# Two attentions of a decoder: quartered score products, whole projections, another division of the copies and another order of work

**Trace summary.** How to read it: one execution, slowest core, us unless ns; L and a number is a source line. 1 busy time by engine, 2 the same in 40 slices (tenths; PEclk the granted TensorE clock), 3 DMA queues, 4 the chain that set the end, 5 groups by cost and what they waited for, 6 DMA issues and landing times.

```text
span 2780.7 us, 96475 instructions
## 1 busy us (share of the span) xinstructions
PE 2494.5 (90%) x35786; PEld 1945.8 (70%) x35786; DVE 2249.6 (81%) x5791; ACT 2001.3 (72%) x3815; POOL 778.1 (28%) x917
## 2 busy tenths in 40 slices
PE   2999992785899999999799999899889999999999
PEld 1666661554788888888666666566678888888887
DVE  6999989787899999999577777678777777777776
ACT  1777763455799999999466666578767777777776
POOL 0444430004566666666233333111130000000000
PEclk9999995785899999999899999889969999999999
DMA  5000000000000000000200000011101111111111
GB/s 173 1 0 0 0 1 15 1 0 2 2 0 0 0 0 0 0 0 0 63 1 0 0 0 0 9 39 43 31 26 47 56 51 57 49 57 49 57 49 50
DMA packets 56803, 64.77 MB, mean 23 GB/s; under 512 B 7696, under 2 KB 35088, under 8 KB 56592
## 3 DMA queue, kind: packets, MB, share of 16 engines
q1 hardware_dynamic: 56720, 63.65, 7.6%
HBM read 59.17 MB, written 4.46 MB: 23 GB/s over the span
## 4 chain that ended last, share of the span: by engine, by line
PE 72%; DVE 16%; issue 8%; ACT 1%; DVEq 1%; POOL 0%; DMA 0%; ACTq 0%; POOLq 0%; SPq 0%
PE ps L918 8%; PE ps L945 5%; PE ps L960 4%; PE ps L1188 4%; PE ps L1190 4%; PE ps L1189 4%; PE ps L1166 4%; PE ps L1168 4%; PE ps L1167 4%; PE ps L932 3%; PE ps L973 3%; PE ps L1085 2%; DVE work L1639 2%; DVE work L1640 2%; DVE work L1646 2%
## 5 line engine op out<-in xcount | busy, mean ns | idle before, releaser
L498 POOL TENSOR_TENSOR work<-work,consts_sb 128x1024 f32<-128x1024 f32 x128 | 247.5, 1933 | 558.5 <-ACT work L621 522.0
L1097 PE MATMUL ps<-work 32*32 32x32 f32 x16384 | 249.8, 225 | 41.8 <-DVE work L1594 29.0
L1097 PEld LDWEIGHTS ps<-work 32*32 32x32 f32 x16384 | 242.5, 145 | 56.2 <-issue 56.0
L918 PE MATMUL ps<-work 128*128 128x512 f32 x512 | 261.3, 612 | 3.2 <-issue 0.4
L1774 DVE TENSOR_TENSOR h_low<-consts_sb,h_up 128x1024 fp32r<-128x1024 f32 x128 | 158.3, 1237 | 110.1 <-ACT h_up L827 109.9
L1166 PE MATMUL ps<-a_low,w_up 128*128 128x512 f32 x512 | 202.9, 396 | 1.3 <-DVE a_low L1749 0.9
L1188 PE MATMUL ps<-h_low,d_up 128*128 128x512 f32 x512 | 199.9, 390 | 2.3 <-DVE h_low L1774 2.3
L1774 DVE TENSOR_TENSOR h_low<-small_w,h_up 128x1024 fp32r<-128x1024 f32 x128 | 158.8, 1241 | 51.7 <-ACT h_up L827 51.5
L1168 PE MATMUL ps<-a_up,w_low 128*128 128x512 f32 x512 | 200.1, 391 | 0.0
L1167 PE MATMUL ps<-a_up,w_up 128*128 128x512 f32 x512 | 200.0, 391 | 0.0
L1189 PE MATMUL ps<-h_up,d_up 128*128 128x512 f32 x512 | 199.4, 390 | 0.0
(11 more groups left out here) (261 smaller groups left out, 6577.0 us busy)
## 6 DMA issues: line engine op xcount, KB each, us to landing
gates_spread<-gate_rows SPq DMA_DIRECT2D x128, 256.0 KB, 3.1
ctxT_all<-in_ctxT SPq DMA_DIRECT2D x1, 4096.0 KB, 12.7
work<-in_ctx SPq DMA_DIRECT2D x64, 64.0 KB, 1.8
work<-in_ctxT SPq DMA_DIRECT2D x64, 64.0 KB, 1.8
out<-x_all SPq DMA_DIRECT2D x16, 256.0 KB, 3.5
big<-in_up SPq DMA_DIRECT2D x1, 2048.0 KB, 9.1
consts_sb<-in_consts SPq DMA_DIRECT2D x1, 936.0 KB
w<-in_key_inT SPq DMA_DIRECT2D x1, 512.0 KB, 3.7
```

The source lines that it names most:

```text
L498: pool.tensor_tensor(KX[:, u].rearrange("p g (h k) -> p g h k", h=PER_SET), KC[:, u].unsqueeze(2).to_broadcast([P, SETS, PER_SET, SEQ]), o ...
L918: pe.matmul(ps[:, g, :], QB[:, u, g, :], KX[:, u, g, :], start=not causal, stop=True).then_inc(s_done, 1)
L1097: ins = pe.matmul(psW[rows, n // 16, :, n % 16], XT[rows, T.u, :, n], YT[rows, T.u, :, n], start=True, stop=True)
```

**Starting point.**

- time, median of 3 runs: 2780.47 us (2778.98 to 2781.19)
- span of the profiled execution: 2780.7 us
- busy: TensorE, VectorE, ScalarE, GpSimd: 90%, 81%, 72%, 28%
- chain that ended last: TensorE, VectorE, issue: 72%, 16%, 8%
- first attention, 100 to 300 us: busy TensorE: 197.7 us at the full clock
- VectorE, row maxima of one bank, 128x512 (L1398), same stretch: 74 took 47.3 us of busy time, 680 ns each
- VectorE, row maxima subtracted (L1408): 74 took 47.3 us, 680 ns each
- VectorE, value bias added (L1385), two a tile: 279 ns each
- VectorE, reciprocal of the head sums (L1417): 257 ns each
- ScalarE, copies of queries (L633, four a tile) and keys (L621, two): 306 and 312 ns each
- TensorE, transpose of a 128x128 tile (L869), in the chain: 0.26 us

**Task.**

```python
# layer 0 (layer 1: plain linear maps with biases, 16 key heads)
xn = rmsnorm(layernorm(x)); xq = round(xn * 127 / max|xn|) / (127 / max|xn|)
q, k, v = xq @ wq.T + bq, xq @ wk.T + bk, xq @ wv.T + bv
sim = einsum('bghnd,bhsd->bghns', q, k) / sqrt(8)
out = einsum('bghns,bhsd->bghnd', softmax(sim), v)
# layer 1
scores = einsum('bhqd,bhkd->bhqk', Q, K) / sqrt(8) + slopes * (k - q), -inf where k > q
out = einsum('bhqk,bhkd->bhqd', softmax(scores), V); x = x + out @ o_w.T + o_b
```

**Patch.** The scores of a tile become four products of 64 rows, 64 columns of queries and 512 columns of keys (set of heads x sequence) in place of two of 128 rows whose left operand was half zeros. For that the queries and keys are projected by one 128-column product each instead of four narrow ones, and copied by one ScalarE instruction each. ScalarE instead of VectorE places the values; the value bias comes in by a product with a row of ones (first attention) or is added, projected, to the turned output (second). In the first attention ScalarE does the first scaling of the rows. The PSUM regions, the waits and the order and lags of the steps are new.

```diff
-        QB = carve(2 * SETS * P).rearrange("p (u g c) -> p u g c", u=2, g=SETS)
+        QT = carve(2 * P).rearrange("p (u c) -> p u c", u=2)
...
-        psQ = bank(4, 2 * P, SETS * SEQ).rearrange("p (g c) -> p g c", g=SETS)
-        psKc = bank(5, 0, SETS * SEQ).rearrange("p (g c) -> p g c", g=SETS)
+        psQ = dict(attn0=bank(5, 0), attn1=bank(4, P))
+        psK = dict(attn0=bank(5, P), attn1=bank(5, 0))
+        psOT1 = bank(5, P)
...
 ScalarE
-                    for g in range(SETS):
-                        ins = act.activation(KC[:, T.u, g, :], psKc[:, g, :], ACT.Identity, bias=bk_s[:, g:g + 1])
+                    act.activation(KC[:, T.u].rearrange("p b k -> p (b k)"), psK[name], ACT.Identity, bias=bk_s[:, 0:1]).then_inc(kc_ready, 1)
...
-                    for g in range(SETS):
-                        for b in range(2):
-                            part = slice(SEQ * b, SEQ * b + SEQ)
-                            ins = act.activation(QB[part, T.u, g, part], psQ[part, g, :], ACT.Identity, bias=bq_s[part, g:g + 1])
+                    act.activation(QT[:, T.u, :], psQ[name], ACT.Identity, bias=bq_s[:, 0:1]).then_inc(qb_ready, 1)
...
+            def copy_v(base):
+                    for h in range(2):
+                        part = slice(SEQ * h, SEQ * h + SEQ)
+                        ins = act.activation(VBp[part, T.u, :, :, h, 0:DH], psV[part, :].rearrange("p (b i d) -> p b i d", b=2, i=PAIRS), ACT.Copy)
+            def turned_output(T):
+                act.activation(OT[:, T.u, :], psOT1, ACT.Identity, bias=sc[:, 30:31]).then_inc(oT_ready, 1)
+            def scaled_rows(T):
+                need(act, aT_raw, T.before(2, NORM["attn0"]))
+                act.activation(xn[:, T.u, :], xs[:, T.t, :], ACT.Identity, scale=tile_col(s_in[:, 0, :], T), bias=tile_col(less_mean_q[:, :], T))\
+                    .then_inc(pre_ready, 1)
...
-            staggered(nc, act, NT, [(1, copy_aT(NORM["attn0"], v_done, b0)), (4, copy_probsT(b0, 0)), (1, copy_k(b0)),
-                                    (4, copy_probsT(b0, 1)), (1, copy_q(b0)), (3, exps(b0))])
+            staggered(nc, act, NT, [(6, copy_probsT(b0, 1)), (5, exps(b0)), (2, copy_aT(NORM["attn0"], v_done, b0)), (0, scaled_rows),
+                                    (3, copy_q("attn0")), (4, copy_v(b0)), (2, copy_k("attn0")), (5, copy_probsT(b0, 0))])
...
-            staggered(nc, act, NT, [(1, copy_aT(NORM["attn1"], v_done, b1)), (4, copy_probsT(b1, 0)), (5, copy_oT(OUTT["attn1"])),
-                                    (1, copy_k(b1)), (4, copy_probsT(b1, 1)), (1, copy_q(b1)), (3, exps(b1))])
+            staggered(nc, act, NT, [(3, copy_probsT(b1, 1)), (0, copy_aT(NORM["attn1"], v_done, b1)), (5, turned_output), (2, exps(b1)),
+                                    (0, copy_k("attn1")), (0, copy_q("attn1")), (1, copy_v(b1)), (2, copy_probsT(b1, 0))])
...
 TensorE
-                    for g in range(SETS):
-                        for b in range(2):
-                            part = slice(SEQ * b, SEQ * b + SEQ)
-                            ins = pe.matmul(psKc[part, g, :], w[:, SEQ * g:SEQ * g + SEQ], aT[:, T.u, part], start=True, stop=True)
-                    ins.then_inc(k_done, 1)
+                    pe.matmul(psK[name], w, aT[:, T.u, :], start=True, stop=True).then_inc(k_done, 1)
...
+                    if name == "attn0":
+                        pe.wait_ge(kc_ready, T.now(base))
+                    pe.matmul(psQ[name], w, aT[:, T.u, :], start=True, stop=True).then_inc(q_done, 1)
...
+                    if bias is not None:
+                        for h in range(2):
+                            side = slice(SEQ * h, SEQ * h + SEQ)
+                            pe.matmul(psV[side, :], ones[SEQ * h:SEQ * h + 1, 0:SEQ], bias[SEQ * h:SEQ * h + 1, :], start=True, stop=False)
...
-                    need(pe, less_max, T.step(SETS, g + 1 - SETS, base))
+                    need(pe, less_max, T.step(SETS, 0, base))
+                    pe.sem_inc(pe_seen, 1)
                     if causal:
-                        pe.matmul(ps[:, g, :], maskq_b[0:MASK_ROWS, :], maskk_b[0:MASK_ROWS, g, :], start=True, stop=False)
-                    pe.matmul(ps[:, g, :], QB[:, u, g, :], KX[:, u, g, :], start=not causal, stop=True).then_inc(s_done, 1)
+                        for g in range(SETS):
+                            pe.matmul(ps[:, g, :], maskq_b[0:MASK_ROWS, :], maskk_b[0:MASK_ROWS, g, :], start=True, stop=False)
+                    for g in range(SETS):
+                        for b in range(2):
+                            rows, part = slice(SEQ * g, SEQ * g + SEQ), slice(SEQ * b, SEQ * b + SEQ)
+                            ins = pe.matmul(ps[part, g, :], QT[rows, u, part], KX[rows, u, b, :], start=not causal, stop=True)
+                    ins.then_inc(s_done, 1)
...
-            staggered(nc, pe, NT, [(3, scores(b0, False, 0)), (3, scores(b0, False, 1)), (3, project_v(b0, small[:, WV0, :], None)), (1, transposed_beside_q(b0, n0)),
-                                   (4, probsT(b0, 0)), (1, project_k(b0, n0, wk0_s)), (4, probsT(b0, 1)),
-                                   (1, project_q(b0, wq0_s, None)), (4, values_of_pairs(b0))])
+            staggered(nc, pe, NT, [(0, transposed_beside_q("attn0", n0)), (2, project_v("attn0", n0, small[:, WV0, :], R("bv0"))),
+                                   (1, project_q("attn0", n0, wq0_s)), (4, values_of_pairs(b0)), (3, probsT(b0, 0)),
+                                   (0, project_k("attn0", n0, wk0_s)), (3, probsT(b0, 1)), (1, scores(b0, False))])
...
-                (3, scores(b1, True, 0)), (3, scores(b1, True, 1)), (3, project_v(b1, small[:, WV1, :], PROJ["attn1"])), (1, transposed_beside_q(b1, n1)),
-                (4, probsT(b1, 0)), (5, outputT(b1, n1)), (1, project_k(b1, n1, wk1_s)), (4, probsT(b1, 1)),
-                (1, project_q(b1, wq1_s, OUTT["attn1"])), (4, values_of_pairs(b1)),
-                (5, out_project(oT_ready, OUTT["attn1"], PROJ["attn1"], lambda u: OT[:, u, :], small[:, WO1, :],
-                                (vb_ready, 2, b1)))])
+                (7, out_project(oT_ready, OUTT["attn1"], PROJ["attn1"], lambda u: OT[:, u, :], small[:, WO1, :], (vb_ready, 4, b1))),
+                (4, values_of_pairs(b1)), (2, project_v("attn1", n1, small[:, WV1, :], None)), (3, probsT(b1, 0)), (5, outputT(b1, n1)),
+                (0, transposed_beside_q("attn1", n1)), (3, probsT(b1, 1)), (1, scores(b1, True)), (0, project_k("attn1", n1, wk1_s[:, :])),
+                (0, project_q("attn1", n1, wq1_s[:, :]))])
...
 VectorE
             def quantised_rows(T):
                 u = T.u
-                need(dve, aT_raw, T.before(2, NORM["attn0"]))
-                dve.scalar_tensor_tensor(out=xn[:, u, :], in0=xs[:, T.t, :], scalar=tile_col(mv[:, 0, :], T),
-                                         in1=tile_col(s_in[:, 0, :], T).to_broadcast([P, P]), op0=ALU.subtract, op1=ALU.mult)\
-                    .then_inc(xn_step, 1)
-                dve.wait_ge(xn_step, T.step(2, 1))
+                dve.wait_ge(pre_ready, T.now())
+                dve.sem_inc(x_seen, 1)
...
-                    dve.wait_ge(s_done, T.step(SETS, g + 1, base))
+                    dve.wait_ge(s_done, T.now(base))
...
-            staggered(nc, dve, NT, [(5, normalised(b0, None)), (3, maxima(b0, 0)), (3, maxima(b0, 1)), (3, less_maxima(b0, 0)), (3, less_maxima(b0, 1)),
-                                    (5, output_stats), (3, place_v(b0, R("bv0"))),
-                                    (0, quantised_rows)])
+            staggered(nc, dve, NT, [(3, maxima(b0, 0)), (3, maxima(b0, 1)), (3, less_maxima(b0, 0)), (5, head_sums(b0)), (3, less_maxima(b0, 1)),
+                                    (0, quantised_rows), (5, normalised(b0, None)), (5, output_stats)])
...
-            staggered(nc, dve, NT, [(5, normalised(b1, OUTT["attn1"])), (6, add_output("attn1", R("bo1"))), (3, maxima(b1, 0)), (3, maxima(b1, 1)),
-                                    (3, less_maxima(b1, 0)), (3, less_maxima(b1, 1)),
-                                    (3, place_v(b1, R("bv1"))), (0, normed_beside_spread(NORM["attn1"]))])
+            staggered(nc, dve, NT, [(0, normed_beside_spread(NORM["attn1"])), (5, head_sums(b1)), (8, add_biased), (5, normalised(b1, OUTT["attn1"])),
+                                    (2, maxima(b1, 0)), (7, biased_output), (2, maxima(b1, 1)), (2, less_maxima(b1, 0)), (2, less_maxima(b1, 1)),
+                                    (8, stats_of_biased)])
```

More of the change, by code:

```diff
@@ L131, in build @@
         Mk = sb("Mk", [P, 2 * PH * NKEY])
-        bq_s = sb("bq", [P, SETS])
-        bk_s = sb("bk", [P, SETS])
+        bq_s = sb("bq", [P, 1])
+        bk_s = sb("bk", [P, 1])
+        less_mean_q = sb("less_mean_q", [P, NT])
         maskq_b = sb("mask_q_bf", [P, P], BF16)
@@ L371, in build @@
         sT_done, tanh_done, pv_done = sem("scoresT_done"), sem("tanh_done"), sem("pv_done")
```

(179 more changed lines are left out.)

10 lines of the change are left out of this document (5 added, 5 removed).

**Estimate beforehand.** TensorE was taken to bound both attentions, falling to 4.4 and 5.1 us a tile; 64 x (0.85 + 1.1) = 125 us less, minus a few us for filling the second pipeline, gave 2658 us, range 2630 to 2705.

**Effect.** The edit saved 4.4% of the run time.

The changed kernel takes 2660.12 us (2656.63 to 2662.36) against 2780.83 us (2778.98 to 2785.11): a ratio of 0.956, 95% interval 0.955 to 0.958, 121 us less. The span of its profiled execution is 2658.0 us.

What follows compares the result with a forecast made beforehand.

Steps and rivals of the forecast that it cites:

- TensorE bounds the attentions: Both attentions: TensorE busy 98.84 of 100 us in the first and 98.40 in the second, more than VectorE or ScalarE.
- VectorE at 3.7 and ScalarE under 4 us a tile don't become the limit: First attention: VectorE falls from 4.95 to some 3.7 us a tile; ScalarE, swapping copies, stays under 4 us.
- The scores go from 1.98 to 1.02 us a tile: Both attentions: four 64-row products of 512 columns take 1.02 us instead of 1.98, saving 0.96 us a tile.
- Whole projections: Queries and keys, both attentions: one 128-column product each, 0.26 us like the table's transpose, together saving about 0.3 us.
- The bias products cost 0.25 us: First attention: two added value bias products cost TensorE about 0.25 us a tile.
- The loop over the two score banks: Banks rewritten only after four VectorE passes: 4.1 us under 4.4 in the first attention, 4.6 under 5.1 in the second.
- Sum: Both attentions, 64 tiles: 0.85 + 1.1 us less a tile, 125 us in all, less a few us for pipeline filling.
- The way to slower: Both attentions: buffers, longer chain and bank loop lock, TensorE waits over 1.2 us a tile, 2810 us; slower given 0.03.

**Why the prediction was right, and which of its terms were not.**

The main cause of the 121 us: TensorE bounds both attentions (98 to 99 of 100 us busy before, 100 after), and the change shortened its list from 5.40 to 4.77 us a tile in the first and from 6.28 to 4.96 us in the second, 64 tiles each. About 68 us of it is the scores as four 64-row products that use four different quarters of the array: with full products put back the kernel took 2728.1 us instead of 2660.1. The four quarters are what counts, not the zeros left out: the kernel before with its score products cut in the same way, but both sets of heads on the same two quarters, took 2819.9 us. Most of the other 53 us is in the second attention. By the chain it comes from the whole projections and from an order in which transposes stand behind transposes and products behind products. Of this one piece is shown by a run of its own: with one transpose moved out of that row the kernel took 17 us more (2676.9 us). The other pieces are read from the chain, 0.44 us a tile of transposes the largest. That ScalarE places the values is not their cause: with the values given back to VectorE the second attention stayed at 4.93 us.

Point by point:

- **TensorE bounds the attentions.** Right. With the bias products left out of its list (0.36 us) the period in the middle of the first attention shortened by as much, from 4.73 to 4.37 us.
- **VectorE at 3.7 and ScalarE under 4 us a tile don't become the limit.** Right: busy share times period gives 3.7 and 3.8 us in the first attention.
- **The scores go from 1.98 to 1.02 us a tile, 0.96 us less in both attentions.** The new duration, read from another attention of the same kernel that had the form already, was exact. The saving was mis-sized: the 1.98 us holds only for the first attention, and with full products in the new order they took 1.84 us there. In the second the scores took 1.72 us beside 0.43 us of masks, so only 0.70 us could go. The instruction behind quartered scores also pays 0.15 to 0.20 us back. Net, against full products in the new kernel, the quarters gave 0.54 and 0.39 us a tile.
- **Whole projections, priced like a transpose at 0.26 us each, give back 0.3 us a tile.** Less: 0.83 us became 0.64 in the first attention and 0.76 became 0.64 in the second. A transpose is one record in the trace and an fp32 product two, so it was the wrong row to price by. The kernel before had a product of the very shape, the output projection of the second attention, at 0.42 us. The new projections took 0.42 us too, and 0.22 us where an instruction of their kind stood in front.
- **The bias products cost 0.25 us.** 0.36 us in the chain. Without them the kernel took 34 us less; 27 us of that passed in the first attention, the rest in stages that the edit didn't touch.
- **Missing: the order of TensorE's list.** It was given no term. In the second attention the transposes, with the gap between them, went from 1.68 to 1.24 us a tile, the output projection from 0.42 to 0.22 (0.44 in some tiles) and the value projection from 0.38 to 0.27; the value products went up, from 0.95 to 1.04.
- **The loop over the two score banks, which are freed only after four VectorE passes, takes near 4.1 us, and 0.15 us a tile is allowed for waits.** No wait appeared, and at 4.35 us a tile the loop still didn't bind.
- **Sum.** Savings of 0.85 + 1.1 us a tile were forecast, 0.63 + 1.32 measured. Both make 1.95 us. That the total is so near (2658 forecast, 2660 measured) is luck: an overestimate of 14 us in the first attention and an underestimate of 14 us in the second, where the missing term lies, cancel.
- **The way to slower** (locked buffers, TensorE waiting, periods of 5.6 and 6.6 us) didn't happen. Another one lies close by: with the first scaling and the values back on VectorE the period of the first attention was 6.66 us and the kernel took 2774.1 us. One short VectorE pass started just behind GpSimd's spread of the keys and lasted 1.77 us instead of 0.29, TensorE waited for it, and its clock fell to 1.2 GHz behind the waits. With the values alone back on VectorE the kernel took 2649.5 us.

**What to carry to other kernels.**

Cutting a half-empty product into quarters gained here only where consecutive products used different quarters: lay the operands out so that one set lies on rows 0 to 63 and the next on rows 64 to 127, and issue the four together. Where TensorE is the limit, put instructions of one kind and shape side by side and price each change of kind by a row of the same trace; price an instruction by its neighbours, not by its name. Before work is moved onto VectorE beside a long GpSimd instruction, look at when its passes with two SBUF inputs will start, not only at the sum of its busy time: here the pass kept its 0.29 us when it started 0.1 us ahead of the GpSimd instruction, and took 1.8 to 2.0 us when it started 0.1 to 0.3 us behind it.

**What was unexpected of the hardware.**

- Four 64x64 products of 512 columns in fp32 took 1.02 us on four quarters of the array and 1.93 us on two quarters used twice, where two full products took 1.72 to 1.98 us. Two such products on two quarters took 1.00 us, hardly less than four on four.
- A transpose took 0.11 us behind another transpose and 0.26 us behind a product of 64 columns or quartered scores; behind a full 128x128 product with 512 columns it took 0.11 us too.
- A 0.29 us pass of VectorE with two SBUF inputs took 1.77 us when it started behind a 1.90 us GpSimd instruction, and 0.29 us when it started 0.1 us ahead of one; through TensorE's waits and the halved clock the first attention took 6.66 us a tile instead of 4.77.
